# A transformer block on eight cores: the row sum before a scale as a queued part of its own, and a group's projections spread over its first 11 steps in place of 15

## What was changed

The sum over the 32 columns of |w| sums was emitted for VectorE when the scale's matmul was taken from the queue, just ahead of it. It becomes a part of its own in the background queue, emitted 3 steps (or 6 steps for the second matrix) before the job is queued. The budget of a step divides what is due by the steps left up to step 11 of a group, not 15. A staging buffer is taken for a new load only when the last reader of its earlier content has been emitted (`st_held`).

```diff
+    sum_tok = {}
+
+    def sum_rows(m):
+
+        V.need(mean_tok[m])
+        sum_tok[m] = V.did(V.e.reduce_sum(mstat[:, 4 * m + 2:4 * m + 3],
+                                          macc[:, m * 32:(m + 1) * 32], axis=AX))
+
     def job_scale(m):
         ms = mstat[:, 4 * m:4 * m + 4]
         def needs():
-            V.need(mean_tok[m])
-            t = V.did(V.e.reduce_sum(ms[:, 2:3], macc[:, m * 32:(m + 1) * 32], axis=AX))
-            PE.need(t)
+            PE.need(sum_tok[m])
...
-    bg.append((lambda: None, [lambda: job_scale(0)]))
+    bg.append((lambda: None, [lambda: sum_rows(0), lambda: job_scale(0)]))
     for k in range(24, 48):
         bg.append(piece_mod(k))
-    bg.append((lambda: job_scale(1), [vec_b]))
+    bg.append((lambda: None, [lambda: sum_rows(1), vec_b, lambda: job_scale(1)]))
...
-    bg.append((lambda: None, [lambda: job_scale(2)]))
+    bg.append((lambda: None, [lambda: sum_rows(2), lambda: job_scale(2)]))
...
-        if credit[0] and bg and under[0] < 4:
+        if credit[0] and bg and under[0] < 4 and not st_held[st_n[0] % 4]:
...
         if s < LAST:
-            run_jobs(job_state["due"] / max(1, 15 - kt))
+            run_jobs(job_state["due"] / max(1, 11 - kt))
```

More of the change, by code:

```diff
@@ L535, in build_nc @@
     st_n = [0]
+    st_held = [False] * 4
     tern_tok = {}
@@ L548, in load @@
             st_n[0] += 1
+            st_held[b] = True
             Y.need(st_free[b])
@@ L554, in red @@
             V.need(st["t"])
+            st_held[b] = False
             st_free[b] = mean_tok[m] = V.did(V.e.reduce_sum(
```

## What the kernel has to compute

```python
# z [8, 2048, 1024]; W_qkv [3072, 1024]; w_gate, w_up [4096, 1024]; w_down [1024, 4096]
sa, ca, ga, sb, cb, gb = silu(c) @ wmod          # six vectors of 1024 per batch item
h = layernorm(x) * (1 + ca) + sa
q, k, v = h @ W_qkv.T                            # 16 heads of 64
x = x + ga * (softmax(q @ k.T / 8) @ v)
h = layernorm(x) * (1 + cb) + sb
# bitlinear(x, w): x rounded to 8 bits per row, w rounded to -1, 0, 1 with
#   scale = 1 / clip(mean(|w|), 1e-5);  wq = clip(round(w * scale), -1, 1) / scale
x = x + gb * bitlinear(silu(bitlinear(h, w_gate)) * bitlinear(h, w_up), w_down)
```

## Baseline

| | |
|---|---|
| time, median of 3 runs | 1670.46 us (1666.13 to 1807.87) |
| the profiled execution: time, span of its slowest core | 1664.23 us, 1662.7 us |
| TensorE matmul, busy | 1414.6 us (85%) |
| VectorE, busy | 1153.4 us (69%) |
| ScalarE, busy | 998.7 us (60%) |
| GpSimd, busy | 368.6 us (22%) |
| exponentials (line 699), 512 of 1025 ns, busy | 507.1 us |
| ScalarE idle before them, until scores came | 182.2 us of 186.2 us |
| mean granted TensorE clock, both dies | 0.958 and 0.957 of full speed |

### Its profile

One profiled execution on the slowest core, in us unless ns is written; L12 is line 12 of the kernel. 1 busy time (PEld: TensorE's weight loads), 2 busy tenths in 40 slices (PEclk: granted clock), 3 DMA queues, 4 the chain that ended last, 5 costly groups with the idle time before them and its releaser, 6 DMA issues.

```text
span 1662.7 us, 28160 instructions; the slowest of 8 cores (1648.8 to 1662.7 us)
## 1 busy us (share of the span) xinstructions
PE 1414.6 (85%) x9702; PEld 957.0 (58%) x9702; DVE 1153.4 (69%) x1835; ACT 998.7 (60%) x1293; POOL 368.6 (22%) x329
## 2 busy tenths in 40 slices
PE   0347989988799899988857769799999999999997
PEld 0233334433344344433324658588889888889886
DVE  4456888786755667567766879867777777777562
ACT  2245777776567777777763316675756556665541
POOL 7000100000054665551023545100101010101011
PEclk9878999999899999999977979999999999999999
DMA  9443565755445453535643344431505060504043
GB/s 288 121 140 113 174 189 177 210 183 168 147 143 157 141 176 140 160 119 193 195 151 106 117 125 154 129 126 33 147 7 173 1 178 1 176 4 130 24 127 116
DMA packets 88364, 222.76 MB, mean 134 GB/s; under 512 B 8480, under 2 KB 37408, under 8 KB 88224
## 3 DMA queue, kind: packets, MB, share of 16 engines
q1 hardware_dynamic: 86496, 214.66, 40.6%
q0 software_dynamic: 1728, 6.29, 2.3%
HBM read 206.24 MB, written 20.97 MB: 137 GB/s over the span
## 4 chain that ended last, share of the span: by engine, by line
PE 59%; DVE 21%; issue 7%; DMA 6%; ACT 4%; POOL 2%; SPq 1%; DVEq 1%; POOLq 0%; ACTq 0%
PE psS L1099 11%; PE psV L1228 11%; PE psS L1107 11%; PE psV L711 10%; PE psS L692 8%; PE psP L392 3%; DMA wm<-wmodT 3%; PE psP L330 3%; DVE Dt L723 2%; DVE Dt L731 2%; DMA stg<-wd 1%; DVE Rt L735 1%; DVE mab L1086 1%; DVE Rt L734 1%; DVE vq L1180 1%
## 5 line engine op out<-in xcount | busy, mean ns | idle before, releaser
L699 ACT ACTIVATE PT<-psS 128x1024 bf16<-128x1024 f32 x512 | 507.1, 1025 | 186.2 <-PE psS L692 182.2
L692 PE MATMUL psS<-Qz,Kz 128*128 128x512 bf16 x1024 | 315.9, 391 | 41.4 <-POOL Qz L379 21.9
L711 PE MATMUL psV<-PT,Vt 128*128 128x512 bf16 x1024 | 293.2, 390 | 19.0 <-DVE Rt L735 19.0
L1099 PE MATMUL psS<-hq,tg 128*128 128x256 bf16 x2048 | 248.9, 276 | 17.7 <-DVE hq L926 17.7
L1107 PE MATMUL psS<-hq,tu 128*128 128x256 bf16 x2048 | 247.0, 274 | 15.2 <-DVE gup L1073 15.2
L1228 PE MATMUL psV<-gq,dt 128*128 128x256 bf16 x2048 | 234.1, 275 | 14.4 <-ACT gq L1187 8.4
L1099 PEld LDWEIGHTS psS<-hq,tg 128*128 128x128 fp8e4 x2048 | 202.2, 99 | 43.9 <-issue 18.6
L1228 PEld LDWEIGHTS psV<-gq,dt 128*128 128x128 fp8e4 x2048 | 201.5, 99 | 41.7 <-issue 16.9
L1107 PEld LDWEIGHTS psS<-hq,tu 128*128 128x128 fp8e4 x2048 | 200.9, 98 | 42.1 <-issue 17.7
L692 PEld LDWEIGHTS psS<-Qz,Kz 128*128 128x128 bf16 x1024 | 93.4, 99 | 180.9 <-issue 108.9
L711 PEld LDWEIGHTS psV<-PT,Vt 128*128 128x128 bf16 x1024 | 101.2, 100 | 152.6 <-issue 43.3
(11 more groups left out here) (129 smaller groups left out, 1572.7 us busy)
## 6 DMA issues: line engine op xcount, KB each, us to landing
stg<-wg SPq DMA_DIRECT2D x64, 512.0 KB, 6.1
stg<-wu SPq DMA_DIRECT2D x64, 512.0 KB, 5.6
stg<-wd SPq DMA_DIRECT2D x64, 512.0 KB, 4.1
dt<-td SPq DMA_DIRECT2D x64, 512.0 KB, 4.9
wm<-wmodT SPq DMA_DIRECT2D x48, 512.0 KB, 10.0
xin<-x SPq DMA_DIRECT2D x16, 512.0 KB, 11.3
xr<-xT SPq DMA_DIRECT2D x32, 256.0 KB, 3.7
x2d<-xr SPq DMA_DIRECT2D x32, 256.0 KB, 2.0
```

The lines of the kernel that those rows point to most:

```text
L692: ins = PE.e.matmul(bankS(2 * b + hd), Kz[c % 2][hd][:, kt * 128:(kt + 1) * 128], Qz[g % 3][hd], start=True, stop=True)
L699: exp_tok[s] = s_free[b] = S.did(S.e.activation(PT[s % NPT], psS[:, b * 1024:(b + 1) * 1024], AF.Exp, scale=0.125))
L711: ins = PE.e.matmul((psA, psD)[hd], Vt[c % 3][:, vo:vo + 128], PT[s % NPT][:, hd * 512:(hd + 1) * 512], start=(kt == 0), stop=(kt == 15))
L1099: ins = PE.e.matmul(bankS(b)[:, o_ * 256:(o_ + 1) * 256], tg[:, w:w + 128], hq[g % 2][:, db * 256:(db + 1) * 256], start=(db == 0), stop=( ...
```

## Timing with the edit

The edit saved 2.4% of the run time.

The changed kernel took 1629.48 us (median of four; 1627.04 to 1686.99) against 1669.61 us for the kernel before in the same comparison: a ratio of 0.9762, 95% interval 0.9735 to 0.9788, or some 40 us less. The granted TensorE clock of the two dies was 0.956 and 0.960 of full speed in the profiled execution, against 0.958 and 0.957 before, so the mean clock does not explain the difference.

The account below looks back on a forecast made before the run. In the attention steps neither TensorE nor ScalarE was held full: both wait in turn for small chains through VectorE and GpSimd. Terms 9 + 2 + 14 + 3 = 28 us off 1670 gave 1642 us, range 1624 to 1662.

Parts of the forecast that it names:

- A budget that ends at step 11 puts the queries' norm about four steps earlier: Group boundaries, first scores waiting for the queries' last row: norm over 4 us earlier, 14 of 17.6 us counted as gain.
- My reading that the scores waited "for GpSimd": Boundary shown: queries' norm matmul at 531.43, keys' at 533.80, then the scores waited 2.37 us for GpSimd.
- 9 us of the two early waits for the row sum, 2 of the 10.4 us of the third: Scale's matmul behind VectorE's queue: 9 of 10.2 us gained in plain attention steps, 2 of 10.4 at the second layernorm.
- The extra steps of delay should cost next to nothing, since ternary pieces have slack.: Later sum and stricter claim of staging buffers: next to no cost, as ternary pieces have slack.
- The bank gap holds back part of the move; a net gain of 3 us: Group's first five steps: moved projections fill idle TensorE, steps 6 to 10 get denser, four-step bank gap limits; net 3 us.
- The denser middle steps make TensorE run behind in every group, by 1 us in each of 32.: Strongest opposing case: TensorE behind the exponentials takes back the whole gain; with new bank-eviction waits 1675 us; no own chance.
- the case that the prediction gave 0.35: Whole kernel: faster by over 2%, chance 0.35.
- the one within 2%: Whole kernel: time within 2% of the kernel before, chance 0.61.

## Review

### Why the prediction was right, and where its sum was short

**The main cause.** The 40 us come mainly from TensorE no longer standing in the attention steps for two short chains through other engines. The larger one is the wait of a group's first scores for the last row of its queries: nine waits, 17.6 us, which the 11-step spread removes. They stand behind nine of the 32 groups (the first two query blocks of the even head pairs, and group 28), those in which a budget over 15 steps emits the norm of the next queries as late as step 13. With the row sum moved in all cases, the kernel took 1637.2 us with the spread over 11 steps in those nine groups alone, against 1657.3 us with the spread in none; with it in the 23 others alone it took 1646.2 us and the nine waits were still 17.6 us. With all projections spread over 11 steps but the norm matmuls of those nine groups held back to step 15, the waits grew to 34.5 us on the slowest core and the time went back to 1669 us. Without these waits the nine groups take 173.6 to 175.4 us, with a spread over 15 steps or over 11. So it is the time at which the norm is issued, and not the place of the projection matmuls, that pays there.

**"A budget that ends at step 11 puts the queries' norm about four steps earlier, more than any of these waits: 14 of 17.6."** Right in mechanism: over 15 steps the norm comes at step 13, over 11 at step 9. The chain behind it stayed 5.0 us long. In it VectorE first casts the keys (two instructions) and rounds a ternary piece (0.7 us each) and only then forms the value that GpSimd waits for: the norm matmul began at 510.79 and took 0.38 us, yet that value was begun at 513.05, behind the three older instructions. The Trainium skill, "PSUM — Partial Sum Buffer", section "Engine vs sequencer instructions", says that the queues of ScalarE, VectorE and GpSimd "are strict FIFO"; the trace agrees. On size it was low: by the lengths of the groups, the nine gave 15.9 us to 20.8 us, by which kernels are compared. My reading that the scores waited "for GpSimd" named only the last link.

**"9 us of the two early waits for the row sum, 2 of the 10.4 us of the third": 11 us.** The sum came out about right, in part by luck: with that part alone the kernel took 1657.3 us (ratio 0.983 to 0.995), 13.5 us less, and the 32 groups were 10.6 us shorter, but the three groups with a scale gave only 7.8 us of it. The third wait was read rightly: it turned into one of 10.2 us for VectorE's result in the second layernorm, and the group shortened by 1.9 us. The second scale gave its 5.5 us whole. The first gave only 0.4 us, as a wait of 3.6 us stayed. The sum was meant to come three steps before its job, but background parts are held while a finished group is being divided, so sum and job were emitted in the same step, 164, and the matmul stood in step 165 as before. The waits also went because the matmuls moved: the second from step 214 to 230, the third from step 505 to behind all 512. With the spread also in place the group with the first scale is 7.0 us shorter, where the spread alone gave 2.3; it is 6.6 us shorter even where that group itself keeps 15 steps and only the nine have 11. So there the gain hangs on where VectorE's backlog happens to lie. And 4.6 us came in groups 28 to 30, which hold no scale. The largest part, 3.2 us, is in group 30, where ScalarE waited 6.1 us for the load of the second layernorm's input before and 0.7 us after. Whether the rule for staging buffers or the shifted background pieces let that load go sooner was not tried.

**"The extra steps of delay should cost next to nothing, since ternary pieces have slack."** It was not quite so. The first ternary piece of the third matrix now waited 30.3 us on GpSimd for its scale, where it had waited 4.7 us. From the last exponential to the end the kernels with the sum moved took 783.4 to 784.8 us in their profiled executions, against 780.5 us before and 782.2 us with the spread alone (medians of the cores). So the delay may have cost 1 to 4 us; that it is the cause was not shown.

**"The bank gap holds back part of the move; a net gain of 3 us" elsewhere.** This is the term that was most mis-sized. Outside the nine groups the spread gave 11 us where the nine kept 15 steps (1646.2 against 1657.3 us; 11.3 us by the lengths of the groups, 8.2 of them in the 11 groups that are neither of the nine nor of odd head pairs), 7.7 us where the nine already had 11 (1629.5 against 1637.2 us), and 5.0 us by the lengths of the groups in the kernel that has the spread alone. Part of it can be seen: under 15 steps what was left for the next step 0 was run there at once. Run through the 512 steps, `run_jobs` leaves work to 16 of the boundaries over 15 steps and to 3 over 11. Over 15 steps TensorE stood for such a keys' norm until the maximum of the norm before (`nkm`) was formed, 2.0 us in one wait before and 4.0 us in two with the sum moved; after, none is left. The prediction has no price for this burst. How the rest divides was not isolated.

**"The denser middle steps make TensorE run behind in every group, by 1 us in each of 32."** It did not happen as a sum. In the 12 groups of odd head pairs, which have most to project, the spread alone cost 1.1 us in all: in a typical one of them steps 8 and 13 of the changed kernel are 1.3 and 1.6 us longer than before and step 15 is 1.7 us shorter. The waits of scores for the exponential rose from 14.3 to 19.0 us. In these waits ScalarE sets the pace; what they cost was not tried by itself.

The forecast of 1642 us lay 12.5 us above the result, within its range; 28 us were forecast and 40 measured. Going from part to part by the measured times, the moved sum gave 13.5 us (11 forecast), the spread in the nine groups 17 to 20 (14 forecast) and in the others 8 to 11 (3 forecast). All three were forecast low, the last by most. The result, 2.4% faster, is the case that the prediction gave 0.35, and not the one within 2% that it held likelier.

### What to carry to other kernels

Where two engines are both busy most of the time in a loop, look for the one value that crosses several in-order queues just before a boundary, and emit its first instruction early by more than the chain is long; measure the chain from its first instruction (here 5.0 us), not by the wait that ends it (2.4 us). When a wait is removed on an engine, look what that engine meets next: if it is the same backlog, as with the third scale here, little of the wait comes back. When a part is moved ahead by some steps, read in which step it is really emitted: here one sum did not move ahead at all. And when a budget is meant to empty a queue, count what is left at the boundary, as that burst can stall on evictions (2 to 4 us here).

### What was not expected

Holding the norm back by some steps cost twice what the 15-step kernel loses there: the largest wait was 7.4 us, in which GpSimd first ran two ternary pieces (1.12 and 1.04 us each) whose loads had just landed, and then the row. A wait that a background load enters is no longer bounded by the instructions of its own chain.
